# Cross-attention in a four-layer transformer: K for two batches in one product group, layer norm split over ACT and POOL

### Which function is being tuned?

```python
for i in range(4):                                   # DIM 256, 16 heads of 64, MLP 1024
    h = ln(x, ln1_g[i], ln1_b[i])
    q, k, v = split(h @ w_qkv[i], 3)
    x = mha(q, k, v) @ w_sa_o[i] + b_sa_o[i] + x      # self-attention, 256 x 256 scores
    h = ln(x, ln2_g[i], ln2_b[i])
    q = h @ w_q[i]
    k, v = split(context @ w_kv[i], 2)                # the context does not change
    x = mha(q, k, v) @ w_ca_o[i] + b_ca_o[i] + x      # cross-attention, 256 x 77 scores
    h = ln(x, ln3_g[i], ln3_b[i])
    x = gelu(h @ w_ff1[i] + b_ff1[i]) @ w_ff2[i] + b_ff2[i] + x
# then Q, K, V, softmax, Wo, residual and layer norm once more, 8 heads of 256
```

### Which lines change?

1. Where the number of the batch is even, `b_qk_pe` projects K for this batch and the next in one group of five matmuls of 156 columns; DVE copies the raw K of the next batch into SBUF that is free in this stage (`knext`: one unused slice of `xres`, and the end of `prob`). In odd batches no K product is made, and ACT and DVE read `knext` instead of the PSUM bank.
2. Stage b is written out for its eight batches (`b_batches`) in place of a hardware loop, K and V read the context where it lies, and `context_to_fixed` is no longer called there.
3. In stage b the norm's scale and bias go from DVE to ACT (`ln_raw_act`, end of slot 5), its rest part from DVE to POOL (`ln_lo`, slot 6), and the bias is added in slot 4 in place of 5.
4. POOL splits the feed-forward weights in pieces (`B_PIECES`, both chunks within an even batch) that are spread over the slots.
5. At the joints of stages some pieces stand in another order: the self-attention weights (`LOW_HI`, `LOW_LO` and the two `_END` tables, which act at the end of a slot), the last projection of stage c, which PE now does in slot 0 of the next layer, and the order of `a_qk_pe`, `a_v_act` and `low_hi` between layers.

```diff
@@ -64,8 +64,11 @@
 LOW_ORDER = [0, 2, 3, 1]
 
 
-LOW_HI = ({0: (0, 1), 1: (2, 3), 2: (4, 5), 4: (6, 7)}, {1: (4,), 2: (5,), 3: (6,), 4: (7,)})
-LOW_LO = ({1: (0, 1), 2: (2, 3), 3: (4, 5), 5: (6, 7)}, {0: (2, 3), 2: (4,), 3: (5,), 4: (6,), 5: (7,)})
+B_PIECES = {0: ((0, 0),), 1: ((0, 1),), 2: ((0, 2),), 3: ((0, 3),), 5: ((1, 0),), 6: ((1, 1),), 7: ((1, 2), (1, 3))}
+LOW_HI = ({0: (0, 1), 5: (6, 7)}, {4: (6, 7)})
+LOW_HI_END = ({1: (2, 3), 3: (4, 5)}, {1: (4, 5)})
+LOW_LO = ({2: (2,), 4: (4,)}, {0: (2,), 2: (4,)})
+LOW_LO_END = ({0: (0, 1), 2: (3,), 4: (5,), 5: (6, 7)}, {0: (3,), 2: (5,), 4: (6,), 5: (7,)})
 
 A_PIECES = {0: (0,), 1: (1,), 3: (2,), 4: (3,)}
 A_PIECES_FIRST = {6: (0, 1), 7: (2, 3)}
...
@@ -511,6 +514,8 @@
                                              start=n == 0, stop=n == 2)
                             if q == 1 and n == 2:
                                 last.then_inc(a_sc, 1)
+            if c1:
+                c_slot_pe(pe, c1, 2, "tail")
...
@@ -530,6 +535,8 @@
             if at(2):
                 p = (s - 2) % NPAIR
                 pe.wait_ge(a_ol, a.pairs + (s - 2) + 1)
+                if p == 4 and mode == "first":
+                    pe.wait_ge(w_lo, a.l * PER_LAYER + NA_HIGH + 4)
...
@@ -543,8 +550,7 @@
             if new and s in A_V and not (s == 7 and mode == "last"):
                 a_v_pe(pe, A_V[s], a.vuses + A_VNTH[s], a.lns + (2 if s == 7 else 1))
             if b0:
-                pe.wait_ge(ctx_b, b0.contexts + 1)
-                b_v_pe(pe, 0, b0.vuses + B_V_OF[0])
+                b_v_pe(pe, 0, b0.vuses + B_V_OF[0], 0)
             if at(1):
                 out_of(1, 1)
...
@@ -591,16 +597,19 @@
             if at(1):
                 hi(1)
                 halves_meet(1, 0)
+            if mode == "first":
+                for i in LOW_HI[a.l > 0].get(s, ()):
+                    low_hi(act, a.l, i)
             if mode == "last" and s == 7:
                 act.wait_ge(a_sc, a.heads + 2 * s)
-                b_qk_act(act, 0, a.uses + NPAIR)
+                b_qk_act(act, 0, a.uses + NPAIR, 0)
...
             elif new:
                 if old(1):
                     act.wait_ge(a_sc, a.heads + 2 * s)
                 a_qk_act(act, (s + 1) % NPAIR, a.uses + s + 1)
             if b0:
                 act.wait_ge(a_sc, a.heads)
-                b_qk_act(act, 1, b0.uses + 1)
...
@@ -615,7 +624,7 @@
             if at(1):
                 halves_meet(1, 1)
             if mode == "first":
-                for i in LOW_HI[a.l > 0].get(s, ()):
...
@@ -652,12 +661,11 @@
             if new:
                 top(0)
             if b0:
-                if a.l == 0:
-                    dve.wait_ge(setup_g, 5)
-                context_to_fixed(dve, 0, a_sc, a.heads)
                 b_top_dve(dve, b0, 0)
             if at(1):
                 lo(0)
+            if b0:
+                b_inverse_dve(dve, b0, 0)
...
@@ -745,6 +753,9 @@
                     pool.wait_ge(b_op, l * QK_USES)
                 pair_hi(pool, a_ot, N(1, 1), a_oh, (s - 1) % 2)
                 pair_lo(pool, a_oh, a_ol, g + 1, (s - 1) % 2)
+            if mode == "first":
+                for i in LOW_LO_END[l > 0].get(s, ()):
+                    low_lo(pool, l, i)
 
...
@@ -759,45 +770,56 @@
         cbh = qkh[:, :, S:S + KP]
         cbl = qkl[:, :, S:S + KP]
 
-        def b_qk_pe(pe, i, use, ln, ctx_b):
+        def b_qk_pe(pe, i, use, ln, b):
 
             pe.wait_ge(pj_free, use - 1 + GIVEN)
             pe.wait_ge(ln_hT, ln + GIVEN)
             for c in range(2):
                 w = BQ + i * 256 + c * P
-                mm3(pe, pj[:, 0:S], cols(W1, w, w + P), (hTh[:, c, :], hTl[:, c, :]), c == 0, c == 1)
-            w = BK + i * 256
-            mm3(pe, pj[:, S:S + KP], cols(W1, w, w + P),
-                (ctxs(cTh, 0, ctx_b, KP), ctxs(cTl, 0, ctx_b, KP)), True, False)
-            last = mm2_rest(pe, pj[:, S:S + KP], cols(W1, w + P, w + 2 * P), (ctxs(cTh, 1, ctx_b, KP), None),
-                            True, "moving")
+                last = mm3(pe, pj[:, 0:S], cols(W1, w, w + P), (hTh[:, c, :], hTl[:, c, :]), c == 0, c == 1)
...
+            if b % 2 == 0:
+                w, k = BK + i * 256, slice(b * KP, (b + 2) * KP)
+                mm3(pe, pj[:, S:S + 2 * KP], cols(W1, w, w + P), (cTh[:, 0, k], cTl[:, 0, k]), True, False)
+                last = mm2_rest(pe, pj[:, S:S + 2 * KP], cols(W1, w + P, w + 2 * P), (cTh[:, 1, k], None),
+                                True, "moving")
             last.then_inc(pj_full, 1)
 
-        def b_qk_act(act, i, use):
+        def knext(r, i):
+            if i < 6:
+                return xres[:, B, :, :].rearrange("p q c -> p (q c)")[r, i * KP:(i + 1) * KP]
+            return prob[r, 0, 320 + (i - 6) * KP:320 + (i - 5) * KP]
+
+        def b_qk_act(act, i, use, b):
             act.wait_ge(pj_full, use)
             m = i % 2
-            act.activation(qkh[:, m, 0:S], pj[:, 0:S], ACT.Copy, scale=SCALE)
+            last = act.activation(qkh[:, m, 0:S], pj[:, 0:S], ACT.Copy, scale=SCALE)
             for j in range(2):
                 r = slice(D * j, D * j + D)
-                last = act.activation(kbk[r, m, j * KP:(j + 1) * KP], pj[r, S:S + KP], ACT.Copy)
+                last = act.activation(kbk[r, m, j * KP:(j + 1) * KP], k_now(r, i, b), ACT.Copy)
             last.then_inc(pj_hi, 1)
 
-        def b_qk_dve(dve, i, use):
+        def k_now(r, i, b):
+            return knext(r, i) if b % 2 else pj[r, S:S + KP]
+
+        def b_qk_dve(dve, i, use, b):
+            m = i % 2
             dve.wait_ge(pj_hi, use)
-            m = i % 2
+            if b % 2 == 0:
+                dve.tensor_copy(knext(slice(0, P), i), pj[:, S + KP:S + 2 * KP])
             dve.scalar_tensor_tensor(qkl[:, m, 0:S], pj[:, 0:S], SCALE, f(qkh[:, m, 0:S]), ALU.mult, ALU.subtract)
             for j in range(2):
                 r = slice(D * j, D * j + D)
                 last = dve.tensor_tensor(kbk[r, m, 2 * KP + j * KP:2 * KP + (j + 1) * KP],
-                                         pj[r, S:S + KP], f(kbk[r, m, j * KP:(j + 1) * KP]), ALU.subtract)
+                                         k_now(r, i, b), f(kbk[r, m, j * KP:(j + 1) * KP]), ALU.subtract)
             last.then_inc(pj_free, 1)
 
-        def b_v_pe(pe, i, use):
...
+        def b_v_pe(pe, i, use, b):
+            ch, cl = (t[:, :, b * KP:b * KP + KC] for t in (cTh, cTl))
 
             pe.wait_ge(v_free, use - 1 + GIVEN)
             w = BV + i * 512
-            mm3(pe, vb[0:KC, 0:256], (cbh[:, 0, 0:KC], cbl[:, 0, 0:KC]), cols(W1, w, w + 256), True, False)
-            last = mm2_rest(pe, vb[0:KC, 0:256], (cbh[:, 1, 0:KC], None), cols(W1, w + 256, w + 512), True,
+            mm3(pe, vb[0:KC, 0:256], (ch[:, 0, :], cl[:, 0, :]), cols(W1, w, w + 256), True, False)
+            last = mm2_rest(pe, vb[0:KC, 0:256], (ch[:, 1, :], None), cols(W1, w + 256, w + 512), True,
                             "stationary")
             last.then_inc(v_full, 1)
 
@@ -889,9 +911,7 @@
             b_scores_pe(pe, a, p, mode)
             b_out_pe(pe, a, p, mode)
             if p % 2 == 0:
-                if p == 0:
-                    pe.wait_ge(ctx_b, a.contexts + 1)
-                b_v_pe(pe, p // 2, a.vuses + B_V_OF[p // 2])
+                b_v_pe(pe, p // 2, a.vuses + B_V_OF[p // 2], b)
             if p == 5:
...
@@ -927,7 +947,7 @@
             if new:
                 if not (p == 7 and mode == "last"):
                     act.wait_ge(b_sc, a.pairs + p)
-                    b_qk_act(act, (p + 1) % NPAIR, a.uses + p + 1)
+                    b_qk_act(act, (p + 1) % NPAIR, a.uses + p + 1, a.b + (p == 7))
                 if p == 6:
                     ln_hi(act, a.vuses + 4, v_free)
...
@@ -946,6 +966,13 @@
                 else:
                     act.wait_ge(a_pv, a.own * 2)
                 b_v_act(act, p // 2, a.vuses + B_V_OF[p // 2])
+            if new and p == 5:
+                ln_raw_act(act, 2 if mode == "last" else 1, a.vuses + 4)
+
+        def b_inverse_dve(dve, a, p):
+            n = p % 2
+            dve.wait_ge(b_ex, a.pairs + p + 1)
+            dve.reciprocal(rsum[:, n, :], psums[:, n, :]).then_inc(b_rc, 1)
 
         def b_top_dve(dve, a, p):
             m = p % 2
...
@@ -972,11 +997,7 @@
             if new:
                 b_top_dve(dve, a, p)
                 if not (p == 7 and mode == "last"):
-                    b_qk_dve(dve, (p + 1) % NPAIR, a.uses + p + 1)
-                if p == 6:
-                    ln_lo(dve, a.lns + 1)
-            if p == 7 and mode != "last":
-                context_to_fixed(dve, b + 1, v_free, a.vuses + B_VUSES + GIVEN)
+                    b_qk_dve(dve, (p + 1) % NPAIR, a.uses + p + 1, b + (p == 7))
             if old(3) and (new or p - 3 < 0):
                 n = (p - 3) % 2
                 dve.wait_ge(b_pc, N(3))
@@ -993,8 +1014,6 @@
                     ln_stats(dve, following(b, mode), a.lns + 1)
                 if p == 3:
```

(56 more changed lines are left out.)

### What does the profiler show before the change?

How to read it: one execution, slowest core, us unless ns; L and a number is a source line. 1 busy time by engine, 2 the same in 40 slices (tenths; PEclk the granted TensorE clock), 3 DMA queues, 4 the chain that set the end, 5 groups by cost and what they waited for, 6 DMA issues and landing times.

```text
span 3388.0 us, 86282 instructions
## 1 busy us (share of the span) xinstructions
PE 3191.1 (94%) x26600; PEld 3022.3 (89%) x26600; DVE 2651.6 (78%) x6602; ACT 2450.0 (72%) x8339; POOL 2193.6 (65%) x2718
## 2 busy tenths in 40 slices
PE   7999999998999999999999999999899999999898
PEld 6888889988888889998888889999888889998876
DVE  6887889865788879875787878986688877986677
ACT  6777788845777778863777778873677777883455
POOL 6776767765767767765776767776667766776211
PEclk9999999999999999999999999999999999999999
DMA  3000000000000000000000000000100000000200
GB/s 100 13 6 12 13 14 19 13 7 24 20 12 11 8 14 19 18 8 18 26 6 12 12 7 19 19 13 0 37 13 12 7 13 14 19 13 13 70 13 13
DMA packets 20689, 59.40 MB, mean 18 GB/s; under 512 B 3120, under 2 KB 7216, under 8 KB 20528
## 3 DMA queue, kind: packets, MB, share of 16 engines
q1 hardware_dynamic: 18656, 55.75, 5.0%
q10 hardware_dynamic: 1872, 1.62, 0.2%
HBM read 55.26 MB, written 2.10 MB: 17 GB/s over the span
## 4 chain that ended last, share of the span: by engine, by line
PE 65%; DVE 13%; issue 9%; ACT 9%; POOL 3%; DMA 1%; DVEq 0%; ACTq 0%; POOLq 0%; SPq 0%
PE sc L510 7%; PE pj L235 5%; PE pt L493 5%; PE pj L236 5%; PE pj L237 5%; PE pv L483 3%; PE pv L235 3%; PE pv L236 3%; PE pv L237 3%; PE sc L235 3%; PE po L235 3%; PE pv L484 3%; PE po L236 2%; PE po L237 2%; PE sc L237 2%
## 5 line engine op out<-in xcount | busy, mean ns | idle before, releaser
L720 POOL TENSOR_TENSOR prob<-prob,rsum 128x512 f32<-128x512 f32 x512 | 535.5, 1046 | 414.7 <-DVE rsum L633 414.6
L576 ACT ACTIVATE prob<-sc,nmax 128x256 f32<-128x256 f32 x1024 | 477.4, 476 | 220.5 <-DVE nmax L628 220.3
L637 DVE TENSOR_TENSOR ptl<-pt,pth 128x512 fp32r<-128x512 f32 x512 | 352.7, 689 | 151.8 <-ACT pth L562 143.8
L628 DVE TENSOR_REDUCE nmax<-sc 128x2 f32<-128x512 f32 x512 | 351.0, 686 | 69.0 <-PE sc L510 60.7
L709 POOL TENSOR_TENSOR otl<-otr,oth 128x256 fp32r<-128x256 f32 x512 | 377.0, 736 | 40.2
L562 ACT ACTIVATE pth<-pt 128x512 fp32r<-128x512 f32 x512 | 306.3, 598 | 89.9 <-PE pt L493 83.1
L483 PE MATMUL pv<-pth,vhl 128*128 128x256 f32 x1024 | 303.4, 318 | 69.9 <-DVE otr L647 51.9
L1013 POOL TENSOR_TENSOR prob<-prob,rsum 128x308 f32<-128x308 f32 x256 | 179.0, 700 | 276.6 <-DVE rsum L963 276.2
L704 POOL TENSOR_TENSOR oth<-otr,ones 128x256 fp32r<-128x256 f32 x512 | 313.9, 613 | 54.5 <-DVE otr L647 52.1
L910 ACT ACTIVATE prob<-sc,nmax 128x77 f32<-128x77 f32 x1024 | 318.3, 323 | 17.4 <-DVE nmax L953 11.3
L235 PE MATMUL pj<-hTh,w0h 128*128 128x256 f32 x1024 | 317.7, 310 | 6.2 <-DVE hTl L343 3.4
(11 more groups left out here) (246 smaller groups left out, 12887.8 us busy)
## 6 DMA issues: line engine op xcount, KB each, us to landing
staged<-in_wts SPq DMA_DIRECT2D x83, 512.0 KB, 3.7
landed<-in_wts SPq DMA_DIRECT2D x11, 512.0 KB, 6.6
out_y<-otr SPq DMA_DIRECT2D x8, 256.0 KB, 2.1
xres<-in_x SPq DMA_DIRECT2D x1, 1792.0 KB, 12.7
brow<-in_rows ACTq DMA_DIRECT2D x4, 384.0 KB, 3.5
prob<-in_wts SPq DMA_DIRECT2D x2, 512.0 KB, 3.8
prob<-in_ctx_t SPq DMA_DIRECT2D x1, 312.0 KB, 5.9
brow<-in_ctx_t SPq DMA_DIRECT2D x1, 312.0 KB, 6.3
```

The source lines that it names most:

```text
L576: last = act.activation(prob[:, j, q * S:(q + 1) * S], sc[j][:, q * S:(q + 1) * S], ACT.Exp, bias=nmax[:, j, q:q + 1], accum_out=psums[:, ...
L628: dve.tensor_reduce(nmax[:, j, 0:2], sc[j][:, :].rearrange("p (q k) -> p q k", q=2), AX.X, ALU.max, negate=True).then_inc(a_mx, 1)
L637: dve.tensor_tensor(ptl[:, j, :], pt[j][:, :], f(pth[:, j, :]), ALU.subtract).then_inc(a_pl, 1)
L720: pool.tensor_tensor(v, v, rsum[:, j, 0:2].unsqueeze(2).to_broadcast([P, 2, S]), ALU.mult).then_inc(a_nm, 1)
```

### What were the times without the change?

| | |
|---|---|
| device time, median of 3 (lowest, highest) | 3388.92 us (3388.75, 3392.22) |
| the profiled execution: its time, its span | 3389.77 us, 3388.0 us |
| mean granted clock of TensorE over the span | 0.986 of full speed |
| PE busy | 3191.1 us, 94% |
| PE weight load busy | 3022.3 us, 89% |
| DVE busy | 2651.6 us, 78% |
| ACT busy | 2450.0 us, 72% |
| POOL busy | 2193.6 us, 65% |
| chain that ended last, by engine | PE 65%, DVE 13%, issue 9%, ACT 9%, POOL 3%, DMA 1% |

### Did it help?

New time over old: 1.0018, so close to no change.

The changed kernel took 3396.88 us (median of 12, 3393.99 to 3399.12) against 3389.82 us for the kernel before in the same sessions (median of 12). The ratio is 1.0018, with a 95% interval from 1.0010 to 1.0027: slower by about 7 us, where 67 us less had been forecast. The profiled execution spans 3397.2 us, 9.2 us more than before.

What follows compares the result with a forecast made beforehand. The prediction took TensorE (PE) to bound cross-attention, where the change mainly acts. From 3388.9 us: odd batches -45, even batches +5, norm and copies -7, joints -20, giving 3322 us, range 3290 to 3356.

Steps and rivals of the forecast that it cites:

- The K group costs 0.47 us a slot: Cross-attention, PE-bound: five K products cost 0.47 us a slot, wider ones about the same; an odd batch loses 3.8 us.
- ACT ends last in an odd batch: Cross-attention: ACT's work becomes 28.2 us, PE's 27.9; odd batch 28.9 us with gaps, gain 2.8, 45 us for 16.
- Even batches pay 0.3 us: Cross-attention: the K group for two batches makes each even batch about 0.3 us longer, 5 us in all.
- The new batch's projection waits less for the norm: Cross-attention: DVE loses the norm and context copies, so the new batch's projection waits less for it; about 7 us saved.
- The joints save 20 us: Between stages and layers: reordered pieces shorten waits for staged weights and slow-clock stretches, with smaller moves; 20 us saved.
- The three layer changes: Feed-forward to next layer's self-attention: second weight wait and its slow stretch go, about 5 us each; a little at the first.
- the second stretch at half clock: Layer changes: PE's slow clock after ACT's second wait for staged weights, once 5.00 us; reordered pieces should remove both.
- The rival named in the prediction: Cross-attention: fuller ACT and DVE's K copies delay bank release, clock drops; 0.5 us in 256 slots, about 3400 us; slower 0.05.

### Why was the prediction wrong?

The change was forecast to take 67 us off (3388.9 to 3322) and added 7. The step that failed is the odd cross-attention batch, in which PE makes no K product: it was to take 28.9 us in place of 31.74, with ACT ending last, and took 32.04. The main cause is that the matmuls it drops were paid back on another engine: PE has 36 matmuls fewer in such a batch, but DVE now sets its pace. Raw K had moved from PSUM to SBUF, so that the subtraction with which DVE forms the rest of K (K less its rounded high part) had both inputs in SBUF, where POOL's instructions hold it up: of 256 such instructions 144 took 538 ns or more, each begun while POOL was at work, in place of 232, and it is the instruction that frees the one bank PE projects into. With that input alone taken from PSUM again, the kernel took 3371.7 us, 25 us less. (That kernel is a probe: in odd batches the bank no longer holds the right K, so its rests of K are wrong. No run shows a correct kernel without the contention.) Making as many K products as before in the changed kernel, unread, cost 0.7 us an odd batch, not 3.8.

Point by point:

- The K group costs 0.47 us a slot and PE bounds the stage: true for the kernel before, where PE was busy 31.59 of 31.74 us. That the group for two batches costs little more is true too: it holds PE for 0.52 us.
- ACT ends last in an odd batch, at 28.9 us, a gain of 45 us in 16 batches: this step failed. It added up the busy times of PE and ACT and took DVE's as falling. DVE's rose, from 28.5 to 29.4 us in an odd batch, although it had lost the norm; the subtractions that it kept became longer. With the contention gone the odd batch took 30.57 us, so 28.9 was too low by 1.7 us even so. ACT was busy 28.8 us there and not 28.2, PE 28.75 and not 27.9, and the forecast allowed 0.7 us of gaps where 1.7 stood: PE stood still for 1.0 us for POOL's division of the probabilities, 0.6 us for the norm's rest and 0.2 us for the bank. What each of these waits is worth in time was not measured.
- Even batches pay 0.3 us: they took 32.38 instead of 31.74 us. With K made in each batch and the norm on ACT and POOL an even batch took 32.14 us, with the norm on DVE too 31.72. So of the 0.64 us about 0.4 are the norm's, and the wider K group with DVE's copies comes to about 0.2, near the forecast.
- The new batch's projection waits less for the norm, 7 us over all: wrong in sign. With K made in each batch and only the norm moved between the two versions, ACT and POOL took 17 us more than DVE (3399.8 against 3382.8 us). The two instructions for scale and bias were put at 0.67 us on ACT, read from a row of the chain of waits, which shows only the part of them that lies on the chain; they took 1.03, ahead of ACT's copies for the next slot, and by the traces the rounding of the new rows began 0.5 us later for it.
- The joints save 20 us: in the profiled executions the stretches around them saved 26 us, but not where it was forecast. The three layer changes, put at 5 us each, gave 8.6 us together; in the second and third layers the second stretch at half clock did go, as forecast. The largest part, 17 us, came between self-attention and cross-attention, where before the change the clock had fallen in three layers, and for which the forecast had no term of its own. Then the new order of the weight pieces made a new wait one batch later. The last piece was split at the end of slot 5, the next weights landed after POOL wanted them in slot 6, PE waited 3.83 us, and its clock fell: 22.4 us in four layers. With the old order alone the kernel took 3374.4 us, 22.5 us less.
- The rival named in the prediction (DVE's additional copies and a fuller ACT delay the bank's release, 3400 us) had the right engine and the right wait, but not the reason: the copy itself takes 0.23 us, in even batches; the delay comes in odd ones, from POOL, and the clock stayed at full speed there. That its time comes so near the measured one is luck: 0.5 us in each of 256 slots is 128 us, which on top of 3322 gives 3450 and not 3400.

By stretches of the profiled executions, in which the change added 9 us, the 76 us between forecast and result divide so. The odd batches make 50 of them (45 to be saved, 4.5 added): 24 went when the contention was taken away, and the other 26 or so are the 1.7 us a batch of the second point. The even batches and the norm make 10 (2 to be saved in sum, 8 added), the joints and the second self-attention batch 16 (20 to be saved; 26 saved, 22.4 added). In whole kernels, taking away the contention gave 25 us and the old order of the pieces 22.5, and both together 49: the kernel then took 3348.0 us, 1.2% below the kernel before, still with the wrong rests of K. Of correct kernels, the one with the old order alone was the fastest, at 3374.4 us, 0.4% below the kernel before. The old order together with the norm on DVE was not run.

### What carries over to other kernels?

Where an operand moves from PSUM to SBUF, the instructions that read it have to be priced anew, above all DVE's with a second input in SBUF while POOL works on SBUF: their length then depends on what POOL does at that moment (here 222 to 1212 ns for the same instruction). Taking work off the engine that bounds a stage is worth at most the distance to the next engine, and with DVE busy 28.5 us of a batch of 31.7 the distance was small before any instruction grew. The busy times of the engines are a floor for a batch and not its forecast: with the contention taken away the busiest had 28.8 us of work, and the batch took 30.6. A weight stream through one staging buffer is a chain: postponing the last use of one chunk postpones the landing of the next, so the place to look for the price of a better order is the first consumer after it, not the stretch that was mended.

### What did the runs show of the hardware?

- DVE, subtraction of 64 x 78 elements: 232 ns at the median (220 to 245) with one input in PSUM, beside a POOL at work or not. With both inputs in SBUF, 222 to 238 ns where no POOL instruction was running at its start (112 instructions), 538 to 1212 ns where one was (144), its end mostly about 0.1 us after the end of POOL's. So the place of the input costs nothing by itself.
- A wait of 3.8 us brought PE's granted clock down to 0.50 for 6.8 us; the window of 10 us behind the wait had 72 matmuls with PE busy throughout, against 87 in such a window at full clock.
- Five products of 78 columns hold PE for 0.47 us, five of 156 columns for 0.52 us. On a PE with slack, putting the narrow ones back cost the batch 0.7 us in place of 3.8.
- Writing out the loop of eight batches, for 32 batches in all, changed the steady batch by nothing that shows: 31.75 against 31.74 us.
